# First attention of a two-attention transformer layer: projections two heads ahead, an even fill, later denominators, four tiles between scores and values

## The diff under test

The order of the filler changes: an even head h now projects queries and keys of head h+1 and queries of h+2; an odd head projects the values for h+1 and h+2 and the keys of h+1. The first fold comes at the head's start and the second at its end. The fill per step is the head's queue divided by its 40 tiles, with a running balance that carries an overspend into the next half step. One more weight slot is loaded at the start, once. The reciprocal of the denominators and the multiplication by it move one and two steps later, after the clamp that frees the bank. LAG goes from 3 to 4, for both attentions. The rope tables are loaded in four blocks between the input's tiles, and the spill of the normalised input is issued one piece every second step of the attention, not at once.

```diff
 def weight_order(self):
+            folds = ([h - 1] if h else []) + ([h] if h == H - 1 else [])
+            o += [("wo2", g) for g in folds]
+            for key in self.fill_first(h):
+                w = self.weight_of(key)
+                o += [("v1", w[1] // 2, u) for u in range(2)] if w[0] == "v" else [w]
+            o += [("wv2", g) for g in folds]
...
         def pump(budget, out):
-            while budget > 0 and queue:
+            due[0] += budget
+            while due[0] > 0 and queue:
                 key, j, cost = queue.pop(0)
+                due[0] -= cost
...
-                    if h + 1 < H:
-                        queue += self.fill_first(h + 1)
-                        rate = (272 if (h + 1) % 2 == 0 else 142) / 40
-                    else:
-                        rate = 106 / 40
-                    for g in ([h - 1] if h else []) + ([h] if h == H - 1 else []):
-                        queue += [(("woa", g), j, 0.4) for j in range(NJ)]
-                        queue += [(("wva", g), j, 0.4) for j in range(NJ)]
+                    due[0] = 0.0
+                    folds = ([h - 1] if h else []) + ([h] if h == H - 1 else [])
+                    queue += [(("woa", g), j, 0.4) for g in folds for j in range(NJ)]
+                    for kind, g in self.fill_first(h):
+                        queue += self.fill_units(kind, g)
+                    queue += [(("wva", g), j, 0.4) for g in folds for j in range(NJ)]
+                    rate = (sum(cost for _, _, cost in queue) + (48 if h == H - 1 else 0)) / 40
...
     def fill_first(self, h):
+        if h % 2:
+            return [("v", h + 1), ("k", h + 1)] if h + 1 < H else []
+        return [("q", h + 1), ("k", h + 1)] + ([("q", h + 2)] if h + 2 < H else [])
...
+        if key == ("q", 1, 3):
+            return
...
-LAG = 3
+LAG = 4
...
 scalar, step i
+                if block_end(i - LAG - 1):
+                    poly_rec(*tiles[i - LAG - 1][:2])
...
 vector, step i
+                if block_end(i - LAG - 2):
+                    poly_out(*tiles[i - LAG - 2][:2])
                 ends(mid)
+                if block_end(i - LAG):
+                    poly_den(*tiles[i - LAG][:2], i - LAG)
...
 gpsimd
-            for s, x in ((2, 0), (3, 0), (0, 2), (1, 2)):
+            for s, x in ((2, 0), (3, 0), (0, 2), (1, 2), (4, 9)):
...
 sync
+                if t in (4, 7, 10, 13):
+                    tb = t // 3 - 1
+                    e.dma_start(out=ROPEC[:, blk(tb)], in_=din["ropec"][:, blk(tb)]).then_inc(S[f"rc{tb}"], 16)
+                    e.dma_start(out=ROPES[:, blk(tb)], in_=din["ropes"][:, blk(tb)]).then_inc(S[f"rs{tb}"], 16)
...
+                if i % 2 == 0 and 16 <= i < 16 + 2 * NTB * NJ:
+                    sp.wait_ge(S["qk"], i)
+                    xn_out(*divmod((i - 16) // 2, NJ))
```

More of the change, by code:

```diff
@@ L109, in weight_order @@
         for h in range(H):
-            if h + 1 < H:
-                o += [("q1", h + 1), ("k1", h + 1)]
-                if (h + 1) % 2 == 0:
-                    o += [("v1", (h + 1) // 2, 0), ("v1", (h + 1) // 2, 1)]
-            for g in ([h - 1] if h else []) + ([h] if h == H - 1 else []):
-                o += [("wo2", g), ("wv2", g)]
+            folds = ([h - 1] if h else []) + ([h] if h == H - 1 else [])
[4 more added lines that the diff above has]
+            o += [("wv2", g) for g in folds]
         o += [("wo1", ic) for ic in range(16)]
@@ L152, in first_attention @@
         self.frees = {}
-        for s in range(4):
+        for s in range(5):
             self.load(s)
@@ L160, in first_attention @@
                 self.group(key)
-        for w, key in ((("q1", 0), ("q", 0, 3)), (("k1", 0), ("k", 0, 3)),
-                       (("v1", 0, 0), ("v", 0, 7)), (("v1", 0, 1), ("v", 0, 7))):
+        for w, key in ((("v1", 0, 0), ("v", 0, 7)), (("v1", 0, 1), ("v", 0, 7)),
+                       (("q1", 0), ("q", 0, 3)), (("k1", 0), ("k", 0, 3))):
             self.load(self.slot[w], key)
         self.steps1 = [([], [], []) for _ in range(self.nt + LAG)]
-        queue = []
+        queue, due = [], [0.0]
         def pump(budget, out):
-            while budget > 0 and queue:
+            due[0] += budget
+            while due[0] > 0 and queue:
                 key, j, cost = queue.pop(0)
+                due[0] -= cost
                 if j == 0:
@@ L174, in pump @@
                     self.release_first(key)
-                budget -= cost
         for i, (pre, mid, post) in enumerate(self.steps1):
@@ L214, in fill_first, with fill_units @@
     def fill_first(self, h):
[L215 to L218, removed]
+        if h % 2:
+            return [("v", h + 1), ("k", h + 1)] if h + 1 < H else []
+        return [("q", h + 1), ("k", h + 1)] + ([("q", h + 2)] if h + 2 < H else [])
+    def fill_units(self, kind, h):
+        if kind == "v":
+            return [(("v", h, pr), j, 0.5) for pr in range(8) for j in range(2 * NJ)]
+        return [((kind, h, tb), j, 1.0) for tb in range(NTB) for j in range(NJ)]
     def length(self, key):
@@ L498, in blk, with block_end @@
             return slice(tb * 512, (tb + 1) * 512)
+        def block_end(i):
+            return 0 <= i < NTL and tiles[i][2] == 4 * tiles[i][1] + 3
         def arm_no(h, qb):
@@ L948, in _ @@
                 ends(mid)
[L949 to L952, removed]
+                if block_end(i - LAG - 1):
+                    poly_rec(*tiles[i - LAG - 1][:2])
                 ends(post)
+            poly_rec(H - 1, NTB - 1)
             act.wait_ge(S["vpm"], 1)
@@ L1083, in rope @@
                 dve.wait_ge(S["pj"], plan.pj[key])
-                dve.wait_ge(S["rc"], 16)
-                dve.wait_ge(S["rs"], 16)
+                dve.wait_ge(S[f"rc{tb}"], 16)
+                dve.wait_ge(S[f"rs{tb}"], 16)
                 e.tensor_tensor(out=t1[0:64, :], in0=p[64:128, :], in1=ROPES[64:128, blk(tb)], op=ALU.mult)
@@ L1135, in poly_pow, with poly_den @@
                                 op=ALU.mult).then_inc(S["pwd"], 1)
-            def poly_out(h, qb, i):
+            def poly_den(h, qb, i):
                 n = arm_no(h, qb)
@@ L1141, in poly_out @@
                 e.tensor_scalar_max(out=ARM[:], in0=ps[4][:], scalar1=1e-6).then_inc(S["arm"], 1)
+            def poly_out(h, qb):
+                n = arm_no(h, qb)
                 dve.wait_ge(S["rec"], n + 2)
@@ L1159, in _ @@
                     poly_pow(i - 1)
+                if block_end(i - LAG - 2):
+                    poly_out(*tiles[i - LAG - 2][:2])
                 ends(mid)
[L1161 to L1164, removed]
+                if block_end(i - LAG):
+                    poly_den(*tiles[i - LAG][:2], i - LAG)
                 ends(post)
+            poly_out(H - 1, NTB - 1)
             for ic in range(16):
@@ L1412, in wload @@
                 e.dma_start(out=W[slot][:], in_=weight_src(name)).then_inc(S[f"w{slot}"], 16)
-            for s, x in ((2, 0), (3, 0), (0, 2), (1, 2)):
-                gp.wait_ge(S[f"x{x}"], 16)
+            for s, x in ((2, 0), (3, 0), (0, 2), (1, 2), (4, 9)):
+                gp.wait_ge(S[f"x{x % 6}"], x_done(x))
                 wload(plan.weights[s])
@@ L1559, in _ @@
             e.dma_start(out=IDENT[:], in_=din["ident"]).then_inc(S["idn"], 16)
-            for t in range(1, 5):
+            for t in range(1, NTT):
                 load_x(t)
[L1562 to L1565, removed]
+                if t in (4, 7, 10, 13):
+                    tb = t // 3 - 1
+                    e.dma_start(out=ROPEC[:, blk(tb)], in_=din["ropec"][:, blk(tb)]).then_inc(S[f"rc{tb}"], 16)
+                    e.dma_start(out=ROPES[:, blk(tb)], in_=din["ropes"][:, blk(tb)]).then_inc(S[f"rs{tb}"], 16)
             e.dma_start(out=TRI[:], in_=din["trim"]).then_inc(S["tri"], 16)
@@ L1580, in rows_out, with xn_out @@
                             allow_slow_non_contiguous=True).then_inc(S["r2"], 16)
-            def xn_out(tb):
+            def xn_out(tb, jc):
+                r = jc % 4
                 sp.wait_ge(S["xn"], 8 * (tb + 1))
[L1584 to L1590, removed]
+                sp.wait_ge(S["pj"], plan.pj["k", 0, 3])
+                sp.wait_ge(S[f"xo{r}"], 16 * (4 * tb + jc // 4))
+                e.dma_start(out=xn_sp[jc][:, blk(tb)], in_=XN[jc][:, blk(tb)]).then_inc(S[f"xo{r}"], 16)
             rows_out()
```

## What the kernel has to compute

```
xn = layernorm(x)
# first attention (16 heads of 128)
q, k, v = rope(xn @ Wq.T), rope(xn @ Wk.T), xn @ Wv.T
scores = causal((q @ k.T) ** 4)
out1 = (scores @ v) / max(scores.sum(-1), 1e-6) @ Wo.T
# second part
attn = softmax_attention(rmsnorm(xn) with Wq2, Wk2, Wv2) @ Wo2.T
mod = 0.1 * tanh(attn @ A)                    # A: 2048 x 16
h = rmsnorm(xn)
gate = silu(h @ W_in.T + mod * (h @ A) @ B)
return x + out1 + xn + (gate * (h @ W_up.T)) @ W_down.T
```

## Baseline

| | us |
|---|---|
| time, median of three | 4856.05 |
| profiled execution, its own time | 4853.7 |
| its span (slowest core; cores 4826.9 to 4852.1) | 4852.1 |
| TensorE busy with matmuls | 4576.1 (94%) |
| VectorE busy | 2334.7 (48%) |
| ScalarE busy | 1530.4 (32%) |
| GpSimd busy | 674.7 (14%) |

### One profiled run, no edit

How to read it: one execution, slowest core, us unless ns; L and a number is a source line. 1 busy time by engine, 2 the same in 40 slices (tenths; PEclk the granted TensorE clock), 3 DMA queues, 4 the chain that set the end, 5 groups by cost and what they waited for, 6 DMA issues and landing times.

```text
span 4852.1 us, 70145 instructions; the slowest of 8 cores (4826.9 to 4852.1 us)
## 1 busy us (share of the span) xinstructions
PE 4576.1 (94%) x23136; PEld 2185.4 (45%) x23136; DVE 2334.7 (48%) x3720; ACT 1530.4 (32%) x2773; POOL 674.7 (14%) x1192
## 2 busy tenths in 40 slices
PE   6889898898899998999899999999999999999999
PEld 4345554455345444444344444444444444444444
DVE  5544455454433555444566502666326661166611
ACT  6454444554400555556422100222002220022200
POOL 0111111111101333333201000001001010001000
PEclk9999999999999999999999999999999999999999
DMA  7721212112343555310344466444864446644465
GB/s 232 47 37 31 40 27 44 36 31 40 93 116 83 139 142 146 80 37 8 82 89 86 90 156 135 91 90 87 177 150 87 88 89 144 152 89 90 85 134 130
DMA packets 182603, 452.60 MB, mean 93 GB/s; under 512 B 26304, under 2 KB 47936, under 8 KB 179568
## 3 DMA queue, kind: packets, MB, share of 16 engines
q0 software_dynamic: 78480, 272.73, 33.0%
q1 hardware_dynamic: 103776, 175.39, 11.9%
HBM read 645.15 MB, written 75.59 MB: 149 GB/s over the span
## 4 chain that ended last, share of the span: by engine, by line
PE 83%; DVE 7%; issue 4%; DMA 2%; ACT 2%; POOL 1%; DVEq 0%; ACTq 0%; POOLq 0%; SPq 0%
PE ps L782 32%; PE ps L847 18%; PE ps L719 8%; PE ps L615 5%; PE ps L640 5%; PE ps L623 4%; PE ps L667 2%; PE ps L730 2%; PE ps L670 2%; PE ps L744 2%; PE ps L650 1%; DVE ps L1090 1%; DVE tr L1087 1%; DVE tr L1086 1%; DVE sa L1134 1%
## 5 line engine op out<-in xcount | busy, mean ns | idle before, releaser
L847 PE MATMUL ps<-gu,r 128*128 128x512 bf16 x4096 | 884.7, 379 | 0.0
L1017 ACT ACTIVATE sn<-ps 128x512 f32<-128x512 f32 x384 | 229.6, 598 | 1496.6 <-PE ps L782 1496.6
L847 PEld LDWEIGHTS ps<-gu,r 128*128 128x128 bf16 x4096 | 400.8, 98 | 483.3
L719 PE MATMUL ps<-xn,w 128*128 128x512 bf16 x2048 | 603.5, 384 | 0.0
L615 PE MATMUL ps<-xn,w 128*128 128x512 bf16 x2048 | 564.8, 384 | 17.4 <-DMA w<-wq1t 17.4
L984 ACT ACTIVATE pt<-ps,negb 128x512 bf16<-128x512 f32 (+3 forms) x640 | 384.5, 625 | 295.8 <-PE ps L730 292.9
L918 ACT ACTIVATE z<-ps 128x512 f32<-128x512 f32 (+3 forms) x640 | 336.4, 532 | 423.6 <-PE ps L650 340.8
L1395 DVE TENSOR_TENSOR ob<-ps,ob 128x512 f32<-128x512 f32 x128 | 88.5, 692 | 738.3 <-PE ps L847 732.0
L667 PE MATMUL ps<-sa,v 128*128 128x512 bf16 (+3 forms) x640 | 226.7, 354 | 78.6 <-POOL sa L1439 44.6
L1350 DVE TENSOR_TENSOR sn<-sn,ps 128x512 f32<-128x512 f32 x128 | 88.1, 688 | 441.3 <-PE ps L782 242.7
L1134 DVE TENSOR_TENSOR sa<-z 128x512 bf16<-128x512 f32 (+1 forms) x320 | 185.4, 596 | 236.7 <-ACT z L918 209.5
(11 more groups left out here) (159 smaller groups left out, 5959.3 us busy)
## 6 DMA issues: line engine op xcount, KB each, us to landing
r<-wint POOLq DMA_DIRECT2D x128, 512.0 KB, 8.3
r<-wupt POOLq DMA_DIRECT2D x128, 512.0 KB, 8.2
r<-wdnt POOLq DMA_DIRECT2D x128, 512.0 KB, 8.9
ob<-base_sp SPq DMA_DIRECT2D x128, 256.0 KB, 8.3
xf<-xnat SPq DMA_DIRECT2D x16, 1024.0 KB, 16.1
base_sp<-xt SPq DMA_DIRECT2D x64, 256.0 KB, 2.6
rx<-xt SPq DMA_DIRECT2D x64, 256.0 KB, 4.0
rb<-base_sp SPq DMA_DIRECT2D x64, 256.0 KB, 4.3
```

Of the source, the lines that this page charges most:

```text
L719: m = e.matmul(ps[b][:], w[:, j * 128:(j + 1) * 128], XN[j][:, blk(key[2])], start=j == 0, stop=j == NJ - 1)
L847: m = e.matmul(ps[b][:], R[n % NR][:, f * 128:(f + 1) * 128], GU[f][:, blk(i)], start=f == 0, stop=f == 31)
```

## A guess before measuring

TensorE was taken to set the time in the first attention, so gains come only from its waits: 65 + 18 + 18 + 9 + 7 - 15 = 102 us, put at 95. Predicted 4761 us, range 4725 to 4815.

## Timing with the edit

The edit saved 2.6% of the run time.

The changed kernel takes 4731.09 us (median; 4730.69 to 4731.11) against 4853.37 to 4867.53 us before: a ratio of 0.9737, 95% interval 0.9712 to 0.9761. The forecast of 4761 us lay 30 us above it, inside its range.

A forecast was written before the change was run, and what follows sets the result against it.

The forecast's parts named there:

- 65 of the 77.9 us of the products' waits go: First attention: even fill and one more tile between scores and products remove 65 of 77.9 us waiting for masked or squared scores.
- The reciprocal taken out of both queues' way gives 18 of the 24.7 us that the column sums wait: First attention: column sums wait 24.7 us for the bank VectorE drains; moving the reciprocal was to remove 18.
- The folds a head's fill apart: 18 of 19.0 us: First attention: the second fold waits 19.0 us for the first one's result; a whole head's fill between them removes 18.
- The later spill spares the 9.1 us weight wait: Projections waiting for a weight: spilling the normalised input later should spare one wait of 9.1 us.
- Six waits of about 2.5 us for the values' second weight: Odd heads, first attention: second weight half lands in 7.1 us, needed after 5; six heads lose about 2.5 each, 15 in all.
- The forecast's way to a slower kernel: Values' loads land much later, 10 us more in seven odd heads, shorter waits only halved: about 4870 us, chance 0.03.
- 7 us from the second attention: Second attention: the longer distance between scores and products removes 7 of its 17.1 us of waits.

## Review

### Why the prediction was right, and where its sum was not

**The main cause: matmuls were moved from heads that were near TensorE's limit to heads that were not.** Before, an odd head of the first attention took 79.8 us, of which its matmuls need 74.7 (counted from their starts, at 0.216 us for 512 columns), and an even head 68.3 us for matmuls worth 53.5, with TensorE waiting on the chain of squares, masks and clamps. One of the four query and key projections of a pair of heads went from the odd to the even head, which left the odd one with values and keys. The odd head now takes 65.8 us (64.4 of matmuls), the even one 68.5 (62.2). In heads 1 to 14 that is 96.3 us less. 85 of them are time that the matmuls left over, about 20 us a pair before and under 8 now. The other 11 are matmuls that left these heads: head 0 got the projection that head 14 has no use for, and did not grow.

The run with everything but the distance of four tiles in place keeps 82.5 of the 96.3 us. The old order with four tiles and nothing else gains 55.0. So the new order with all that goes with it is worth 41 to 83 us of the 96, and the distance 14 to 55, by which is counted first. A balance that spreads each head's fill evenly, with the work left in its old heads, does not move the kernel's time (ratio 1.0006, interval 0.9993 to 1.0018); with earlier loads of the next weight it could have brought some 23 us, by estimate. The move was not run by itself: in the 82.5 us it stands together with the folds set apart (19.0 us of waits before) and the balance.

**"65 of the 77.9 us of the products' waits go" (TensorE waiting to multiply masked or squared scores by the values): they did (2.7 us left), but that was not the measure.** The run with the balance alone took 60.2 us of these waits away without any gain in time: column sums, folds and queries' weights waited 54.1 us longer in their place. I read it so: in a chain that is itself too slow for the few matmuls beside it, the wait goes to whichever matmul comes next. The sum came out near the truth because the fill was evened out over the heads as well, which gives those waits matmuls to vanish behind.

**"The reciprocal taken out of both queues' way gives 18 of the 24.7 us that the column sums wait": wrong.** That wait rose to 35.8 us. Putting reciprocal and product back into the clamp's own step leaves it at 38.0 us and the four cores that kept the full clock within about 4 us, so moving them did nothing measurable. 15.3 of the 35.8 us are one wait in the last head: VectorE stands 14.1 us before the load of a broadcast row, and the clamp comes behind it. Before, it stood there 4.6 us; now the last head reaches that step sooner after the load is issued. With that wait 24 steps later it is gone, and on the two cores that kept the full clock the first attention is 11 to 12 us shorter. Without it 20.5 us are left, 4 less than before and not 18. In the old order four tiles alone took this wait from 24.7 to 3.1 us; why it is back with the new order was not tried.

**"The folds a head's fill apart: 18 of 19.0 us": right**, no such wait is left. **"The later spill spares the 9.1 us weight wait": right in size**; the stage before the first product went from 139.3 to 130.5 us, though which of spill, rope blocks and load order did it was not tried apart.

**"Six waits of about 2.5 us for the values' second weight": right on the slowest core.** There are six for the odd heads, 16.2 us there, the longest 3.4; on another core 7.4 us in all. The forecast's way to a slower kernel, loads of the values' weights that land much later, did not open: they took 6.3 us to land (median), 7.1 before.

**"7 us from the second attention": too small.** The waits for the mask fell by the 7.3 us forecast (17.1 to 9.8), but the stage got 19.1 us shorter on the slowest cores, 13.8 by the medians of the eight. Three tiles there alone bring it back to 776.3 to 787.2 us, from 767.3 to 769.8, and four tiles alone in the kernel before bring it to 765.8 to 770.0, so the distance is the cause. What the sum missed goes along with the granted clock, 0.978 to 0.987 in that stage before and 0.991 to 0.996 after, and with gaps that the list of waits doesn't hold; how much is which was not measured.

**Not in the sum:** 16.1 us of projections that wait for VectorE's rope to empty a bank, new in the changed kernel; and what the list of waits does not hold. In heads 1 to 14 the listed waits fell by 67.1 us (110.6 to 43.5), the time by 96.3: the 11 us of matmuls that went to head 0 make up part of the difference, short gaps and stretches at a lower clock the rest.

So the mechanism, TensorE's idle time filled by an even fill and a longer distance, was right. That its sum of 102 us, put at 95, came within 30 us of the 125 measured is partly luck: 18 us for the denominators that did not come, and 16 us of new waits left out, stand against 12 us too little for the second attention and against what the move of matmuls brought beyond the products' waits.

### What to carry to other kernels

Compare, phase by phase, the time with what the limiting engine's instructions need there: here filler moved from a phase near that limit into one that is limited by something else was nearly free (64 matmuls worth 13.8 us made heads 2 to 12 longer by 1.3), and total or mean busy shares hide it. Do not add up waits by releaser and expect their sum: take one kind away in a phase whose chain is too slow, and others can grow by as much (60.2 us gone, 54.1 back). After such a change look for fixed loads that now stand before a faster stage, as the 14.1 us for which VectorE stood before the broadcast row in the last head.

### What the runs showed that I had not expected

In the six experiments some cores (two to eight of them) granted TensorE 0.81 of its clock. It began during the layernorm, 45 to 102 us after the start, and ended at 205 to 263 us. That is neither of its two levels (1.2 and 2.4 GHz) and not a mixture within the stretch: full-width matmuls start 0.26 us apart there, evenly, where they start 0.215 us apart on a core of the same run at full clock. The timeline of the changed kernel with three tiles, core 2:

```profile
227.99 0.44 PE L679 MATMUL ps<-sa,v 128*128 128x512 bf16 x1
228.25 0.43 PE L682 MATMUL ps<-sa,ones 128*128 128x512 bf16 x1
228.51 0.83 PE L635 MATMUL ps<-w,xn 128*128 128x256 bf16 x5
```

and the mean of 140 to 240 us on cores 2 and 1 of that run, TensorE's clock third from the end, with core 2's of 280 to 320 us between them (the first mean holds 3 us at half the clock):

```profile
140.00:240.00 100.00, 96.31 (x476) 49.84 (x477) 48.27 (x78) 46.59 (x93) 10.27 (x23) 0.80 0.28 45
...
280.00:320.00 40.00, 36.89 (x213) 17.96 (x212) 27.97 (x47) 20.89 (x42) 7.60 (x16) 1.00 0.48 91
...
140.00:240.00 100.00, 94.62 (x596) 56.18 (x595) 50.61 (x81) 54.59 (x113) 12.98 (x28) 0.98 0.29 52
```

The Trainium skill, "TensorE: Matmul & The Clock Gate", section "Seeing it yourself", tells of such a third level, 13/16 of the clock, set by a current limit for a whole die and held while the load lasts. The level agrees (0.81). The rest does not in these stretches: in that run cores 2 and 3 of one die had it, with all four of the other die, and cores 0 and 1 not, and on core 2 it ended at 259 us while the matmuls went on at 1.00. In the run with three tiles in the second attention alone, only cores 0 and 1 had it. Why it comes in some runs and not in others stays open.
